# An attention block with a quantised FFN: weight scales by head group, FFN rows split as they are unpacked, the first stage and the hand-over in another order

## The chip, the cores and the metric

One core of one Trainium2 chip. The metric is the time of one execution on the device, in microseconds (us). PE is TensorE, DVE VectorE, ACT ScalarE, POOL GpSimd, SP SyncE, which here only issues DMAs. Before: 1314.32 us, the median of 3 runs (1313.18 to 1314.89).

## What is computed

```python
xn = layernorm(x)                                  # x: (2, 1024, 1024) fp32, no weights
q, k, v = (xn @ w for w in (wq, wk, wv))           # 32 heads of 32, each w 1024 x 1024
q, k = rotary(q), rotary(k)                        # even and odd elements of a head
p = softmax(causal(q @ k.T / sqrt(32)))            # per batch and head: 64 pairs
low, high = W_q & 15, W_q >> 4                     # 4-bit weights, interleaved
w = (interleave(low, high) - zero) * scale         # groups of 64: zero, scale each
out = x + (p @ v) @ wo + xn @ w.T
```

## The kernel before

Every fp32 operand of a large matmul is split into a high and a low fp16 half, and a product is three matmuls (high x high, high x low, low x high) into one bank. A weight is first multiplied by a power of two (`w_up`) taken from the matrix's largest absolute value: a maximum per slab on DVE, an all-reduce over partitions on POOL, then five small steps on DVE (`pow2_scales`, L181).

One core runs three stages one after the other; each engine has its own hand-written order, and semaphores tie them together.

**First stage** (`norm_*`, L268 to L623). 16 tiles of 128 tokens. Per tile: statistics on DVE (L445, two instructions a tile), square root on ACT, inverse on DVE (L457 to L462), `normal` on ACT (L368: x normalised; L373: high half), low half on POOL (L355; tiles 0 and 1 on DVE, L468), transposes on PE (L584, 8 for each half), stores to `xnT` by ACT (L378) and DVE (L473). The halves have two buffers. Statistics are taken for groups of 2, 2, 2, 2, 4, 4 tiles (`GROUPS1`). Beside this, V of the first batch (tiles 0 to 7): tile 0 in fp32 from the raw weight (L570), tiles 1 to 7 as 48 matmuls each (L591 to L593) with Wv split into `wslot` by ACT (L388) and DVE (L484), evacuated by ACT (L394) and DVE (L492). DVE also reduces Wq and Wk whole, in 8 slabs (`slab_max`, L501): one scale each for all heads.

**The products** (`qk_*`, L625 to L1157). 32 products, n = 8g + m: head group g (8 heads, 256 columns), m = 0 to 3 for Wq and 4 to 7 for Wk over four blocks of 512 tokens. Each is 48 matmuls (L1148 to L1150) into banks 2(n%2) and 2(n%2)+1, so product n+2 waits for rotation n (`s_pr`). DVE's pass n rotates product n (L1025 to L1028), takes the low half of rotated product n-1 (L1005), and then does what the tables put into it: a weight split (`split`, L1013, after ACT's high half, L962), an unpacking (L1043 to L1049), a maximum of Wo (L1054), the low half of a job (L1079). POOL combines the rotated parts (L953, L954). ACT's pass n takes the high halves (L988); then it waits for the low half of n, which DVE makes in its pass n+1, issues four stores of product n (L822), and does the high half of job n (L971). Here "pass n" is that of DVE; ACT's work that it waits for in pass n is the rest of ACT's n-1.

A job makes one of 16 row blocks of the FFN's weight (8) and of Wo (8) into halves for `w_scr`. Before: unpacked FFN rows go to DRAM (`wf_raw`), their maximum is taken, both scales are ready in pass 13, and jobs 0 to 15 run one a pass from 14 to 29, each with its load. Wq's part of group g+1 is split in pass 8g+4, Wk's part of g in pass 8g (with group 0's Wk in pass 0). SP issues loads and stores in one order, each issue behind its waits (`qk_sync`). Five segments of the first scores lie in each product from 27 on (L771).

**The attention** (`attn_*`, L1159 to L1640). 64 pairs, each some 11.5 us of PE: score segments for row maxima two pairs ahead (L771), scores with the maximum subtracted in the matmul (L1509), exponentials (L1364), halves, products with V, and one "piece" (24 matmuls, L233 to L235) of V of batch 1, the FFN or the output. A pair's first scores wait for its row maxima, which PE transposes (L778), ACT and DVE halve (L810, L802) and SP moves into a row of `q_st` (`max_rows`, L1163). SP's order at the start:

```python
            max_rows(0)

            for n in (NGRP * CH - 2, NGRP * CH - 1):
                ...
                        chunk_out(sp, n, part, ab, src[:, n % 2, ab])
                if n == NGRP * CH - 2:
                    store_piece(0)
            for n in range(PAIRS):
                if n + 3 < PAIRS:
                    load_qk(sp, n + 3)
```

## Time and profile before

| | |
|---|---|
| median of 3 runs | 1314.32 us (1313.18 to 1314.89) |
| the profiled execution | 1315.12 us, its span 1313.2 us |
| PE busy | 1270.7 us (97%), 10712 matmuls |
| DVE, ACT, POOL busy | 983.1 (75%), 758.1 (58%), 838.6 us (64%) |
| mean granted clock of PE | 0.991 |

The span is the time from the first to the last instruction. Busy time is read against it; PE is the busiest engine by far, so its idle time is what there is to explain: the list of waits names for each group of instructions which engine or DMA ended the idle time ahead of it. A timeline gives an instruction or a run of equal ones with start and duration, and in brackets the idle time before it. Matmuls overlap, and a single one of 512 columns is shown as 0.38 us where they follow each other every 0.216 us. A granted clock of 1.00 is 2.4 GHz, 0.50 is 1.2 GHz.

### The profile page before, as it was taken

The numbers are of one execution on the slowest core, as the hardware profiler recorded it, in microseconds if no ns is written. First come the engines' busy times: TensorE is split into PE (matmuls) and PEld (weight loads), VectorE is DVE, ScalarE is ACT, GpSimd is POOL, SyncE is SP. The second block draws the span as 40 slices with busy tenths as digits, with TensorE's granted clock in tenths as the row PEclk, the third lists the DMA queues.
The fourth block names the chain that finished last, engine by engine and source line by source line (L and its number), as shares of the span: only waits on it lengthen the run. The fifth ranks groups of instructions, "written<-read, shape, count | busy, mean of one in ns | idle before, by whom it ended". The sixth has DMA issues, their size and how long they took to land.

```text
span 1313.2 us, 28666 instructions
## 1 busy us (share of the span) xinstructions
PE 1270.7 (97%) x10712; PEld 698.8 (53%) x10712; DVE 983.1 (75%) x2253; ACT 758.1 (58%) x1303; POOL 838.6 (64%) x568
## 2 busy tenths in 40 slices
PE   6987999999999998999999999999999999999998
PEld 3444444444444444665566566566555665655543
DVE  7675489886556776888888888888888888888221
ACT  5555111112222146888887878878878877877600
POOL 1232133324334236998999999999999999999700
PEclk9988999999999998999999999999999999999999
DMA  7746965633646446576753333343484465432241
GB/s 276 264 131 132 202 190 169 199 121 111 221 149 184 136 118 71 67 116 109 98 149 123 98 114 98 100 153 125 119 197 127 118 173 108 112 93 70 71 142 55
DMA packets 177481, 177.52 MB, mean 135 GB/s; under 512 B 75712, under 2 KB 133056, under 8 KB 177344
## 3 DMA queue, kind: packets, MB, share of 16 engines
q1 hardware_dynamic: 161024, 159.96, 46.4%
q10 hardware_dynamic: 16320, 15.73, 3.7%
q8 instruction: 86, 1.41, 0.5%
q14 instruction: 51, 0.42, 0.1%
HBM read 108.13 MB, written 59.90 MB: 128 GB/s over the span
## 4 chain that ended last, share of the span: by engine, by line
PE 72%; DVE 14%; ACT 4%; issue 4%; DMA 2%; ACTq 2%; POOL 1%; SPq 1%; POOLq 0%; DVEq 0%
PE bank L233 9%; PE bank L234 9%; PE bank L235 9%; PE bank L1509 8%; PE bank L771 8%; PE bank L1148 5%; PE bank L1150 5%; PE bank L1149 5%; PE bank L1537 5%; PE bank L1538 5%; DVE arena L791 3%; DVE arena L1005 2%; ACTq L822 1%; DVE arena L1433 1%; DMA arena<-in_L_attn_wv 1%
## 5 line engine op out<-in xcount | busy, mean ns | idle before, releaser
L1289 POOL TENSOR_TENSOR arena<-arena 128x768 f16<-128x768 f32 x384 | 627.6, 1662 | 66.8 <-DVE arena L1433 61.4
L1364 ACT ACTIVATE arena<-bank 128x512 f32<-128x512 f32 x448 | 262.9, 587 | 73.4 <-PE bank L1509 72.6
L788 DVE CUSTOM_DVE_ANT_0 bank<-bank,arena 128x128 f32<-128x128 f32 (+3 forms) x512 | 241.8, 500 | 75.0 <-PE bank L771 75.0
L1371 ACT ACTIVATE arena<-arena 128x768 f16<-128x768 f32 (+1 forms) x320 | 248.3, 776 | 6.1
L233 PE MATMUL bank<-wslot,xnT_h 128*128 128x512 f16 x640 | 243.3, 380 | 1.4 <-ACT xnT_l L1348 1.2
L234 PE MATMUL bank<-wslot,xnT_h 128*128 128x512 f16 x640 | 242.1, 378 | 0.0
L235 PE MATMUL bank<-wslot,xnT_l 128*128 128x512 f16 x640 | 242.1, 378 | 0.0
L1509 PE MATMUL bank<-arena 98*128 98x128 f16 (+3 forms) x1152 | 221.2, 273 | 6.3 <-DMA arena<-arena 5.0
L771 PE MATMUL bank<-arena 96*128 96x512 f16 (+3 forms) x768 | 221.6, 327 | 5.5 <-DVE arena L791 5.5
L953 POOL TENSOR_TENSOR arena<-arena 128x512 f32<-128x512 f32 x32 | 52.0, 1624 | 227.0 <-DVE arena L1028 220.0
L1148 PE MATMUL bank<-xnT_h,arena 128*128 128x512 f16 x512 | 194.0, 379 | 0.1
L1150 PE MATMUL bank<-xnT_h,arena 128*128 128x512 f16 x512 | 194.0, 379 | 0.0
L1149 PE MATMUL bank<-xnT_l,arena 128*128 128x512 f16 x512 | 194.0, 379 | 0.0
L791 DVE TENSOR_REDUCE arena<-bank 128x1 f32<-128x512 f32 x256 | 169.2, 682 | 22.4 <-PE bank L771 22.4
L1537 PEld LDWEIGHTS bank<-arena 128*128 128x128 f16 x2304 | 160.4, 96 | 30.3
L1538 PE MATMUL bank<-arena 128*128 128x65 f16 x2304 | 176.2, 192 | 0.0
L1537 PE MATMUL bank<-arena 128*128 128x65 f16 x2304 | 175.9, 194 | 0.0
L1538 PEld LDWEIGHTS bank<-arena 128*128 128x128 f16 x2304 | 151.5, 98 | 30.2
L1509 PEld LDWEIGHTS bank<-arena 98*128 98x128 f16 x1152 | 92.9, 97 | 70.8 <-ACT arena L1364 11.3
L1364 ACT ACTIVATE arena<-arena 128x512 f32<-128x512 f32 x128 | 79.6, 622 | 66.6 <-DVE arena L1426 66.5
L235 PEld LDWEIGHTS bank<-wslot,xnT_l 128*128 128x128 f16 x640 | 61.6, 96 | 77.1 <-issue 0.6
L988 ACT ACTIVATE arena<-arena 128x512 f16<-128x512 f32 x64 | 36.9, 618 | 111.5 <-issue 66.3
(122 smaller groups left out, 1678.0 us busy)
## 6 DMA issues: line engine op xcount, KB each, us to landing
arena<-v_scr SPq DMA_DIRECT2D x64, 130.0 KB, 2.5
arena<-in_L_attn_x SPq DMA_DIRECT2D x16, 512.0 KB, 8.5
q_scr<-arena ACTq DMA_DIRECT2D x64, 128.0 KB
w_scr<-arena SPq DMA_DIRECT2D x32, 256.0 KB, 2.2
arena<-q_scr SPq DMA_DIRECT2D x64, 128.0 KB, 2.6
arena<-k_scr SPq DMA_DIRECT2D x64, 128.0 KB, 2.5
wslot<-w_scr SPq DMA_DIRECT2D x16, 512.0 KB, 4.4
arena<-in_L_attn_x SPq DMA_DIRECT2D x32, 256.0 KB, 3.1
```

The costliest lines, as they stand in the source:

```text
L233: pe.matmul(acc[:], xnT_h[:, c, at], w_h, start=(c == 0), stop=False)
L234: pe.matmul(acc[:], xnT_h[:, c, at], w_l, start=False, stop=False)
L235: ins = pe.matmul(acc[:], xnT_l[:, c, at], w_h, start=False, stop=(c == IC - 1))
L771: pe.matmul(segment_bank(cnt)[:, 0:w], q_st[0:KR, k, t * P:(t + 1) * P], k_st[0:KR, k, k0:k0 + w], start=True, stop=True).then_inc(s_a, 1)
L1148: pe.matmul(acc[:], qk_wh[:, w, c, ab], hi, start=(c == 0), stop=False)
L1149: pe.matmul(acc[:], qk_wh[:, w, c, ab], lo, start=False, stop=False)
L1150: ins = pe.matmul(acc[:], qk_wl[:, w, c, ab], hi, start=False, stop=(c == IC - 1))
L1289: nc.gpsimd.tensor_tensor(p_l[:, n % 2, cs], p32[:, cs], p_h[:, n % 2, cs], ALU.subtract).then_inc(s_lop, 1)
L1364: act.activation(p32[:, 512 * u:512 * u + 512], src, ACT.Exp, scale=scale).then_inc(s_exp, 1)
L1509: ins = pe.matmul(acc[:, col:col + tiles * P], k_st[0:KR + 2, k, kt * P:(kt + 1) * P], q_st[0:KR + 2, k, t * P:(t + tiles) * P], start=Tru ...
L1537: pe.matmul(acc, p_h[:, n % 2, at:at + P], v, start=(kt == 0), stop=False)
L1538: ins = pe.matmul(acc, p_l[:, n % 2, at:at + P], v, start=False, stop=(kt == t))
```

## The change

1. **Scales of Wq and Wk by head group.** The whole-matrix maxima go. Each group's 256 columns of Wq and Wk are loaded, reduced by `raw_max`, all-reduced and scaled on their own (group 0 in the first stage, group g in passes 8g-7, 8g-6 and 8g-4), and the exponential has a scale for each group. Wq's part of group g+1 is split in pass 8g+6.
2. **The FFN's scale by a bound.** It comes from |zero x scale| and |(zero - 15) x scale| (`bound`, pass 1), not from the unpacked rows.
3. **FFN rows split as unpacked.** `wf_raw`, its stores and loads and the four maxima's work on the rows go; a job takes the row block that lies in `wa[a]`. Jobs lie in passes 5 to 24 (`JOBS_AT`), unpackings in 5 to 23.
4. **First stage.** x tile 0 in two halves, statistics tile by tile and then by two, three buffers for the halves, `normal` and high half as separate steps, transposes of two tiles within each tile's matmuls, tiles 0 and 1's low halves on POOL; group 0's Wq split in step 6 (ACT) and 7 (DVE).
5. **Hand-over.** SP moves pair 1's row maxima before it stores the last two K products and V piece 0; V pieces get a third buffer.

The core of the diff:

```diff
+        xh = [words(at, 512).bitcast(F16).rearrange("p (a e) -> p a e", a=2) for at in (24704, 25216, 26752)]
+        xl = [words(at, 512).bitcast(F16).rearrange("p (a e) -> p a e", a=2) for at in (25728, 26240, 27264)]
+        wa = [words(23616, 1024), words(26752, 1024)]
+        zs = words(26752, 256).rearrange("p (k n) -> p k n", k=2)
+        zs_out = words(27008, 256).rearrange("p (k n) -> p k n", k=2)
+        job_out = words(24656, 2048).bitcast(F16).rearrange("p (k r n) -> p k r n", k=2, r=2)
...
+        GROUPS1 = [(0, 1), (1, 1)] + [(t, 2) for t in range(2, TT, 2)]
...
+        def raw_max(dve, g, w):
+            dve.wait_ge(s_raw[w], 32 * (g + 1))
+            return nc.vector.tensor_reduce(wmx[:, QK[g] + w:QK[g] + w + 1], qk_raw[:, w], AX.XY, ALU.max,
+                                           apply_absolute_value=True)
...
+            x_low(0)
+            x_low(1)
             pool.wait_ge(s_wmax, 1)
-            pool.partition_all_reduce(w_absmax[:, 2:3], wmx[:, 4:5], P, RMAX).then_inc(s_wall, 1)
-            pool.wait_ge(s_xl, 2)
-            for t in range(2, TT):
-                if t == 14:
-                    pool.wait_ge(s_bgm, 9)
-                    pool.partition_all_reduce(w_absmax[:, 0:2], wmx[:, 13:15], P, RMAX).then_inc(s_all2, 1)
-                pool.wait_ge(s_xh, t + 1)
-                wait(pool, s_tr, 2 * (t - 1))
-                nc.gpsimd.tensor_tensor(xl[:, t % 2], xt[:, t % 8].rearrange("p (e a) -> p a e", a=2), xh[:, t % 2],
-                                        ALU.subtract).then_inc(s_xl, 1)
+            pool.partition_all_reduce(w_absmax[:, WV:WV + 1], wmx[:, WV:WV + 1], P, RMAX).then_inc(s_wall, 1)
+            for t in range(2, 10):
+                x_low(t)
...
+            pool.wait_ge(s_gm, 1)
+            pool.partition_all_reduce(w_absmax[:, QK[0]:QK[0] + 2], wmx[:, QK[0]:QK[0] + 2], P, RMAX).then_inc(s_gall, 1)
+            for t in range(10, TT):
+                x_low(t)
...
+            stat(4)
+            for c in range(4, IC):
                 wv_low(c)
             v_low(0)
-            slab = 0
-            for k in range(1, 8):
-                transposed(2 * k)
-                transposed(2 * k + 1)
-                if k == 1:
-                    variance(2)
-                if k < 7:
-                    if 2 * k + 2 in FIRST_OF:
-                        inverse(FIRST_OF[2 * k + 2])
-                else:
-                    for ab in range(2):
-                        dve.wait_ge(s_qwh, ab + 1)
-                        ins = nc.vector.scalar_tensor_tensor(
-                            qk_wl[:, 0, :, ab, :], qk_raw[:, 0].rearrange("p c (m a) -> p a c m", a=2)[:, ab],
-                            w_up[:, 0:1], qk_wh[:, 0, :, ab, :], ALU.mult, ALU.subtract)
-                    ins.then_inc(s_qwl, 1)
-                v_low(k)
-                for n in range(SLABS_AT.get(k, 0)):
-                    slab_max(slab)
-                    slab += 1
-                if 2 * k + 4 in FIRST_OF:
-                    variance(FIRST_OF[2 * k + 4])
-                if k == 5:
-                    dve.wait_ge(s_bgm, 8)
-                    for w in range(2):
-                        ins = nc.vector.tensor_reduce(wmx[:, 13 + w:14 + w], wmx[:, 5 + 4 * w:9 + 4 * w], AX.X, ALU.max)
-                    ins.then_inc(s_bgm, 1)
-                if k == 6:
-                    dve.wait_ge(s_all2, 1)
-                    pow2_scales(dve, chain, 0, 2)
-                    chain(nc.vector.tensor_tensor(exp_scale[:], w_down[:, 0:1], w_down[:, 1:2], ALU.mult))
-                    nc.vector.tensor_scalar(exp_scale[:], exp_scale[:], 1.0 / (QK_SCALE * XN_SCALE) ** 2,
-                                            float(HD) ** -0.5, ALU.mult, ALU.mult).then_inc(s_up2, 1)
+            transposed(2)
+            stat(5)
+            variance(3)
+            inverse(3)
+            for t in range(2, 8):
+                v_low(t - 1)
+                if t == 7:
+                    dve.wait_ge(s_xl, 12)
+                    split_low(dve, 0, 0)
+                transposed(2 * t - 1)
+                if t == 5:
+                    dve.wait_ge(s_gall, 1)
+                    pow2_scales(dve, chain, QK[0], QK[0] + 2)
+                    group_scale(dve, chain, 0).then_inc(s_up, 1)
+                if t < 7:
+                    stat(2 * t + 2)
+                    stat(2 * t + 3)
+                    variance(t + 2)
+                    inverse(t + 2)
+                transposed(2 * t)
+                if t == 3:
+                    raw_max(dve, 0, 0)
+                    raw_max(dve, 0, 1).then_inc(s_gm, 1)
+            transposed(15)
+            v_low(7)
...
+                        if n == 0 and c == 3:
+                            transposes(2 * t - 1)
+                        if n == 0 and c == IC - 1:
+                            ins.then_inc(s_v, 1)
+                            transposes(2 * t)
+                        if t == 7 and n == 1 and c == 3:
+                            transposes(15)
+                ins.then_inc(s_v, 1)
...
-        UNPACK_AT = {2: (0, 0), 3: (0, 1), 5: (1, 0), 6: (1, 1), 8: (2, 0), 9: (2, 1), 11: (3, 0), 12: (3, 1)}
...
-        MAX_AT, SCALE_AT, FIRST_JOB, IDENT_AT, CONST_AT = 12, 13, 14, 15, 25
...
+        UNPACK_AT = {5: (0, 0), 7: (0, 1), 11: (1, 0), 13: (1, 1), 15: (2, 0), 19: (2, 1), 21: (3, 0), 23: (3, 1)}
+        WO_MAX_AT = {3: 0, 4: 1, 9: 2, 10: 3}
+        RAW_MAX_AT = {n: (g, w) for g in (1, 2, 3) for w, n in enumerate((8 * g - 7, 8 * g - 6))}
+        SCALE_AT = {8 * g - 4: g for g in (1, 2, 3)}
+        SCALE_COLUMNS = {1: (QK[1], FFN + 1), 2: (QK[2], WO + 1), 3: (QK[3], PART)}
+        BOUND_AT, IDENT_AT, CONST_AT = 1, 26, 25
+        JOBS_AT = {5: [(0, 0)], 7: [(1, 0)], 11: [(0, 1)], 13: [(1, 1)], 14: [(None, 0)], 15: [(0, 2)], 16: [(None, 1)],
+                   17: [(None, 2)], 18: [(None, 3)], 19: [(1, 2), (None, 4)], 20: [(None, 5)], 21: [(0, 3)],
+                   22: [(None, 6)], 23: [(1, 3)], 24: [(None, 7)]}
+        JOB = [job for n in sorted(JOBS_AT) for job in JOBS_AT[n]]
+        JOBS = len(JOB)
+        FFN_JOBS = 15
...
-            def store_unpacked(k):
-                for a in range(2):
-                    wait(sp, s_unp, 2 * k + a + 1)
-                    sp.dma_start(wf_raw[4 * a + k], wa[:, a]).then_inc(s_was, 16)
...
+            next_raw(1, 0)
+            wait(sp, s_tr, 2 * TT)
+            for i, table in enumerate((w_zero, w_scale)):
+                sp.dma_start(zs[:, i], table.rearrange("g (r n) -> (g r) n", n=P)).then_inc(s_zs, 16)
             store_v(sp, 1)
-            wait(sp, s_bgm, 8)
+            next_raw(1, 1)
+            wait(sp, s_wl, IC)
+            wait(sp, s_v, 2)
             load_wo(0)
-            load_raw(1)
             sp.wait_ge(s_vw0[1], 16)
             load_unpack(0)
             load_wo(1)
-            store_unpacked(0)
+            load_wo(2)
+            store_job(0)
+            next_raw(2, 0)
             load_unpack(1)
-            load_wo(2)
+            store_job(1)
+            next_raw(2, 1)
             load_wo(3)
-            store_unpacked(1)
+            load_wo_chunk(0)
+            load_wo_chunk(1)
+            store_job(2)
             load_unpack(2)
-            load_job(0)
-            load_raw(2)
-            store_unpacked(2)
-            load_unpack(3)
-            load_job(1)
-            store_unpacked(3)
-            for j in range(JOBS):
-                if j == 2:
-                    load_raw(3)
+            for j in range(3, JOBS):
                 store_job(j)
-                if j + 2 < JOBS:
-                    load_job(j + 2)
-                if j == 9:
+                if j == 3:
+                    next_raw(3, 0)
+                if j == 5:
+                    next_raw(3, 1)
+                if j == 8:
+                    load_unpack(3)
+                if JOB[j][0] is None and JOB[j][1] + 2 < IC:
+                    load_wo_chunk(JOB[j][1] + 2)
+                if j == FFN_JOBS - 1:
...
+                    wait(act, s_ps, g * CH)
+                    split_high(act, g, 1)
+                elif m == 6 and g + 1 < NGRP:
+                    wait(act, s_ps, g * CH + TC)
+                    split_high(act, g + 1, 0)
...
-                if FIRST_JOB <= n < FIRST_JOB + JOBS:
-                    job_high(n - FIRST_JOB)
+                for job in JOBS_AT.get(n, ()):
+                    job_high(JOB.index(job))
...
+                    scales(SCALE_AT[n])
+                if m == 0:
+                    split_low(dve, g, 1)
+                elif m == 6 and g + 1 < NGRP:
+                    split_low(dve, g + 1, 0)
+                for job in JOBS_AT.get(n - 1, ()):
+                    job_low(JOB.index(job))
...
+                if n == BOUND_AT:
+                    bound()
+                if n in RAW_MAX_AT:
+                    rg, rw = RAW_MAX_AT[n]
+                    ins = raw_max(dve, rg, rw)
                 if n in WO_MAX_AT:
                     wo_max(WO_MAX_AT[n])
-                if n == MAX_AT:
-                    two_maxima()
-                if n == SCALE_AT:
-                    two_scales()
-                if FIRST_JOB < n <= FIRST_JOB + JOBS:
-                    job_low(n - FIRST_JOB - 1)
+                    if WO_MAX_AT[n] == 3:
+                        dve.wait_ge(s_wom, 4)
+                        ins = nc.vector.tensor_reduce(wmx[:, WO:WO + 1], wmx[:, PART:PART + 4], AX.X, ALU.max)
+                if n in RAW_MAX_AT and RAW_MAX_AT[n][1] == 1:
+                    ins.then_inc(s_gm, 1)
...
-            max_rows(0)
-            for n in (NGRP * CH - 2, NGRP * CH - 1):
+            def last_of_k(n):
...
+                if n == 0:
+                    last_of_k(NGRP * CH - 2)
+                    last_of_k(NGRP * CH - 1)
+                    store_piece(0)
...
+            scales = [act.alloc_register(f"exp_scale_bits{g}") for g in range(NGRP)]
+            for g in range(NGRP):
+                act.reg_load(scales[g], exp_scale[0:1, g:g + 1].bitcast(I32))
```

Left out: names and columns of the scale arrays, the loads' helpers, ACT's new order in the first stage (as the text above has it), `bound`, and the V buffers.

## Rows read from the trace of the kernel before

**Rows 1.** PE's waits, whole execution: what waited, for what: us in total, times, longest.

```profile
PE bank L584 <- POOL arena L355: 13.6, 8, 8.4
PE bank L562 <- ACT arena L368: 10.4, 1, 10.4
...
PE bank L1509 <- DMA arena<-arena: 5.0, 1, 5.0
```

**Rows 2.** DVE in order of time (start us, us, line, operation, idle before): two rotations.

```profile
145.45 0.69 DVE L1025 TENSOR_TENSOR arena<-bank,arena 128x512 f32<-128x512 f32 x1 [5.75 <-PE bank L1150]
...
155.81 0.69 DVE L1025 TENSOR_TENSOR arena<-bank,arena 128x512 f32<-128x512 f32 x1 [7.88 <-PE bank L1150]
```

**Rows 3.** DVE, passes 19 and 20: their rotations, a split, the next pass.

```profile
343.46 0.69 DVE L1025 TENSOR_TENSOR arena<-bank,arena 128x512 f32<-128x512 f32 x1
...
353.24 0.68 DVE L1025 TENSOR_TENSOR arena<-bank,arena 128x512 f32<-128x512 f32 x1
...
362.92 2.74 DVE L1013 SCALAR_TENSOR_TENSOR arena<-arena,w_up 128x512 f16<-128x512 f32 x4 [4.93 <-ACT arena L962]
...
366.77 0.69 DVE L1025 TENSOR_TENSOR arena<-bank,arena 128x512 f32<-128x512 f32 x1
```

**Rows 4.** ACT, pass 19: its DMA issues (ACTq) and a job's high half.

```profile
348.24 2.44 ACTq L822 DMA_DIRECT2D q_scr<-arena  x4
350.86 1.15 ACT L971 ACTIVATE arena<-arena,w_up 128x1024 f16<-128x1024 f32 x1 [7.60 <-issue]
```

**Rows 5.** POOL, pass 20: its second rotation instruction.

```profile
357.40 1.71 POOL L954 TENSOR_TENSOR arena<-arena 128x512 f32<-128x512 f32 x1
```

**Rows 6.** DVE: a maximum of a slab, and an unpacking's first operation twice.

```profile
160.49 2.27 DVE L1054 TENSOR_REDUCE fmx<-arena 128x1 f32<-128x2048 f32 x1
...
170.85 1.75 DVE L1043 TENSOR_SCALAR arena<-arena 128x1024 int32<-128x1024 int32 x1
...
283.17 0.69 DVE L1045 TENSOR_SCALAR arena<-arena 128x1024 int32<-128x1024 int32 x1
```

**Rows 7.** PE in order of time, first stage: start us, us, line, operation, idle before.

```profile
12.18 8.19 PE L570 MATMUL bank<-arena 128*128 128x512 f32 x16
...
22.49 7.08 PE L570 MATMUL bank<-arena 128*128 128x512 f32 x16
29.41 0.38 PE L591 MATMUL bank<-wslot,xnT_h 128*128 128x512 f16 x1
...
52.78 1.50 PE L584 MATMUL bank<-ident,arena 128*128 128x128 f16 x24
...
126.11 1.89 PE L584 MATMUL bank<-ident,arena 128*128 128x128 f16 x16 [8.37 <-POOL arena L355]
...
134.89 0.38 PE L1148 MATMUL bank<-xnT_h,arena 128*128 128x512 f16 x1
```

**Rows 8.** PE by stretch: us, busy, then the granted clock (PEclk), DMA.

```profile
128.00:130.00 2.00, 1.80 (x12) 0.50 0.00 0
484.00:490.00 6.00, 5.76 (x38) 1.00 0.82 87
500.00:502.00 2.00, 2.00 (x6) 0.50 0.20 50
```

**Rows 9.** DVE: the first statistics, of two tiles.

```profile
4.39 2.56 DVE L445 BATCH_NORM_STATS2 stats<-arena 128x6 f32<-128x512 f32 x4 [4.39 <-DMA arena<-in_L_attn_x]
```

**Rows 10.** PE in order of time, pairs 0 and 1 of the attention.

```profile
483.40 0.39 PE L1509 MATMUL bank<-arena 98*128 98x512 f16 x1 [1.21 <-ACT arena L1364]
...
497.33 0.61 PE L1509 MATMUL bank<-arena 98*128 98x512 f16 x1 [4.97 <-DMA arena<-arena]
```

**Rows 11.** DVE, pair 0: the low half of pair 1's maxima.

```profile
486.38 0.28 DVE L802 SCALAR_TENSOR_TENSOR arena<-bank,arena 8x128 f16<-8x128 f32 x1 [0.40 <-ACT arena L810]
```

**Rows 12.** SP, pair 0: it issues pair 1's maxima.

```profile
489.77 1.42 SPq L1163 DMA_DIRECT2D arena<-arena  x2
```

**Rows 13.** DMA issues, products' first half: line, KB each, median us to landing.

```profile
arena<-in_L_attn_wq SPq DMA_DIRECT2D x4, 512.0 KB, 10.9
```

More of the change, by code:

```diff
@@ L324, in norm_sync, with wv_used @@
-            load_slab(7)
-            store_v(sp, 0)
+            def wv_used(c):
+                wait(sp, s_wl, c)
+                if c < IC:
+                    wait(sp, s_vfirst, c)
+                else:
+                    wait(sp, s_v, 2)
+            for k in range(2):
+                sp.dma_start(xt[:, 0, 512 * k:512 * k + 512], x_tiles[0][:, 512 * k:512 * k + 512]).then_inc(s_x0[k], 16)
+            load_x(1)
+            for j in range(4):
+                sp.dma_start(w_raw[:, 2 * j:2 * j + 2, :], wv_rows(j)).then_inc(s_wv[j], 16)
@@ L497, in v_low @@
                         ALU.mult, ALU.subtract).then_inc(s_vl0, 1)
[L499 to L505 removed]
+            for t in range(2):
+                stat(t)
+                variance(t)
+                inverse(t)
@@ L516, in norm_dve @@
             transposed(0)
             transposed(1)
-            wv_low(1)
-            wv_low(2)
-            inverse(1)
-            for c in range(3, IC):
+            stat(2)
+            stat(3)
+            variance(2)
+            dve.wait_ge(s_wall, 1)
+            pow2_scales(dve, chain, WV, WV + 1)
+            nc.vector.tensor_scalar(v_first_scale[:], w_up[:, WV:WV + 1], V_SCALE, None, ALU.mult).then_inc(s_wup, 1)
+            inverse(2)
+            for c in range(4):
+                wv_low(c)
@@ L558, in norm_pe @@
+            transposed(15)
+            v_low(7)
         def norm_pe(pe):
@@ L598, in norm_pe @@
             first_transposes(1)
-            for c in range(4):
+            for c in range(IC):
                 first_chunk(c)
-            transposes(0)
-            transposes(1)
-            for c in range(4, IC):
-                first_chunk(c)
+                if c == 3:
+                    transposes(0)
+                    transposes(1)
             pe.wait_ge(s_th, 2)
@@ L720, in build @@
         s_vh = sem("v_high_ready")
-        s_vw = [sem(f"v_written{k}") for k in range(2)]
+        s_vw = [sem(f"v_written{k}") for k in range(3)]
         s_xf = [sem(f"addend_loaded{k}") for k in range(3)]
@@ L837, in load_v @@
             wait(sp, s_pv, QT * (n - 3))
-            for k in range(2):
-                if n < H:
+            if n < H:
+                for k in range(2):
                     wait(sp, s_vw0[k], 16)
-                else:
-                    wait(sp, s_vw[k], 16 * V_PIECES // 2)
+            else:
+                for k in range(3):
+                    wait(sp, s_vw[k], 16 * len(range(k, V_PIECES, 3)))
             v_all = v_scr.rearrange("b h t p c -> (b h) t p c")[n].rearrange("t p c -> p t c")
@@ L1455, in evacuate @@
                 if y_use == 0:
-                    wait(dve, s_vw[yb], 16 * V_PIECES // 2)
+                    wait(dve, s_vw[yb], 16 * len(range(yb, V_PIECES, 3)))
                 wait(dve, s_yw[yb], 16 * y_use)
```

422 lines of the change are left out of this document (192 added, 230 removed).

## The prediction

> **What bounds the kernel now.** I read the page's busy times first (the table above): TensorE (PE) is busy in 97% of the span, so there is little to win but its idle time and its slow time. PE's waits come next [rows 1]: 13.6 us for the low halves of x that POOL computes, 10.4 us before the first instruction, and 5.0 us for a DMA. No wait lies inside the 32 products of Wq and Wk (from 134.89 us to the attention): that stage is bound by PE, and product follows product every 10.36 us, as VectorE's (DVE's) waits for the first two show [rows 2]. But being hidden there says nothing of the margin, so the third thing to read is the chain of DVE, ScalarE (ACT) and POOL behind one product [rows 3 to 6].
>
> **First stage: to the first product at 134.89 us.** One tile of V is 48 matmuls, as many as a product, so 10.36 us; 24 transposes take 1.50, 0.16 of it the last one's drain, so 0.056 us each and 0.9 for a tile's 16; the fp32 product of tile 0 takes 8.0 and 6.9 us. Tile 1 begins at 29.41 [rows 7]. If nothing stalled, tiles 1 to 7 (72.5 us) and the transposes of x tiles 2 to 15 (14 x 0.9 = 12.6 us) would end at 114.5, not 134.9; the 20 us are the gaps, the longest 8.37 us, and the low clock after them (still 0.50 at 128 to 130, after PE resumed at 126.11) [rows 7, 8].
> The change removes 8 slab maxima from DVE, 2.27 us each like the one of the same size shown [rows 6], spreads the statistics over pairs of tiles, gives the halves of x a third buffer and computes each pair well ahead. I laid the new order out with durations of before. Tile 0 alone needs 1.28 us less of statistics (2.56 for two) [rows 9]: PE starts near 8.8. DVE reduces the four slabs of Wv until 20.4, stores two transposed tiles (1.3), takes two statistics (2.5 + 0.4) and five scale steps (1.1): Wv's scale is there at 25.6. PE ends tile 0 at 27.4, starts tile 1 at 28.0, waits 1.4 us for the low half of row block 4 (ACT puts 2.4 us of tile 2 before it), and ends it near 40.7. From there each of the six steps has 12.14 us of PE (a tile and two transposed tiles, 10.36 + 1.8). ACT and DVE need about 11.5 us for a step's ring (V out 1.8, store 0.6, two statistics 2.9, inverse 1.5, four ACT passes 4.7), so PE leads it, with 1.5 to 2.3 us in hand for the second low half. Two short waits at the first step (1.2) and one at the end (1.6: transposed tile 13 is stored by DVE only behind the split of Wq's group 0, 2.7 us) remain. 40.7 + 72.8 + 0.9 + 2.8 = 117.2; I take 117.5 for the first product of Wq. **Gain 17.4 us.** Bounds: 114.4 without those waits, 121 if the ring of ACT and DVE leads by 0.6 us in each step.
>
> **The products: what a DVE pass costs.** A pass n is: rotate product n (2.40 us), then the low part of the rotated product n-1 (to 4.7). Only then may ACT send out product n-1: its four stores take 2.44 us of its queue, to 7.4. Then comes a job's high half (1.15, to 8.55), and DVE ends with the low half (1.2): 9.78 us from 343.46 to 353.24 [rows 3, 4]. With a weight split in the pass, ACT does the job, then the split; DVE's split ends 12.4 us after the pass began and the pass 13.53 (353.24 to 366.77) [rows 3]. Before, a pass with a job holds nothing else, only 3 of 32 passes hold job and split, and a split is due four products later. PE needs rotation n only for product n+2, so DVE may be 10.36 - 2.48 = 7.9 us late.
> The change puts more into these passes. Unpacking costs 4.3 us beside POOL (1.75 + 1.26 + 1.26) and 3.2 us after it (0.72 + 1.26 + 1.26); a maximum 2.2 [rows 6]. And the split for the next group moves from pass 4 of 8 to pass 6, due two products later.
> Product 8: pass 6 starts as product 6 ends. The split is ready 12.4 us on, PE is ready after 10.36. PE waits 2.1 us. Passes 7 to 13 (9.0, 13.5, 9.1, 11.0, 9.0, 9.8, 9.0) then leave DVE on time again at pass 14, with 0.9 us in hand.
> From pass 14 to the split due at product 24: split + job 13.53; job + unpack 13.02; split + job 13.53; job + maximum 11.98, twice; job + unpack 13.02; two jobs 10.98; job + unpack 13.02; and in pass 22 the split at 12.4. Sum 113.5 us. PE needs 9 x 10.36 = 93.2 from the end of product 14 to the start of product 24. It waits **20.3 us** more: 2.1 at product 16, 0.6, 1.6, 2.6 and 0.6 at 20 to 23, and some 12.7 us at 24. After so long a gap the clock will be half for about 4.5 us (126.1 to past 130, and 497.3 to 502) [rows 7, 8, 10]; product 24 is then 2.3 us longer. Behind it DVE is still late by 4 to 7 us, and the head start of the two score passes absorbs that: 2.3 us in all. **Loss 2.1 + 20.3 + 2.3 = 24.7 us.** Bounds: 20 (passes that overlap by some 0.5 us each) and 29 (DVE enters pass 14 late by 3, or loads come late).
> What disappears is hidden work: the store and load of unpacked rows is off DVE and ACT, and in their chain it cost nothing. Its cover was PE; now SP's queue has fewer issues, but each job's store holds it until the low half is there. The loads queued behind (group weights, Wo chunks, unpack inputs) are issued 13 us or more ahead of use between passes 14 and 22.
> A rule can be weighed here. The first operation of an unpacking takes 1.75 us while POOL rotates and 0.69 us when POOL idles [rows 6], and I count the three in question at 0.69, since POOL ends 5.9 us into the pass (359.1 against 353.24) and they begin at 9.8 [rows 3, 5]. The Trainium skill (SBUF — State Buffer, "SBUF: two separate sides") calls the port pair shared by the two engines an exclusive lock, held for a whole instruction. By that rule, should POOL run late into them, three more waits of 1.06 us would make the loss 27.9 us; the trace agrees with it on the pair of rows.
>
> **The hand-over.** PE waits 1.2 us for the first exponentials, since DVE runs late to the end, and 4.97 us before pair 1 [rows 10]. That wait ends with the row maxima of pair 1. DVE has them at 486.66, SP issues them only at 489.77, behind the stores of the last K products, and they land at 497.3 among that traffic [rows 10 to 12]. Then PE runs at 0.50 until about 502 [rows 8], which loses half of 4.7 us, 2.3. The change puts these maxima ahead of the K stores. They would be issued some 4 us into pair 0, and in a quiet queue land by about 8; pair 0 ends at about 9.7. The last passes no longer hold jobs, so DVE is on time again. Late next are the K stores, needed only for pair 24, and the store of V piece 0, which the third buffer of V pieces covers (without it ACT would wait some 5 us for it). **Gain 5.0 + 2.3 + 1.2 = 8.5, taken as 8.0 us**, as the maxima may still come a little late; bounds 5.0 (the longer wait alone) and 8.5.
> The exponent scale by head group is three more registers read once; pair by pair the attention is unchanged and costs nothing more. The small reductions and all-reduces of each group (0.2 to 1.3 us) lie before PE's stall only where the pass waits for ACT anyway.
>
> **The sum.** 1315.12 us is the profiled execution's own time (span 1313.2, 1.9 around it); the median of the runs is 1314.32, 0.8 lower. 1315.1 - 17.4 + 24.7 - 8.0 = 1314.4, so 1313.6 against the median: two gains given back by a new stall.
>
> **The rivals.**
> 1. The products are never held up, that is, the longer passes overlap in a way that my chain misses. For it: no wait in the products before. Against it: every pass length is measured, and each link is a semaphore in the code. 1314.3 - 17.4 - 8.0 = 1288.9 us. Chance 0.12.
> 2. Slower: loads enter the chain. SP issues in order behind job stores; when a Wo chunk or group load reaches DVE or ACT late between passes 14 and 22, each us goes straight into product 24's start, since nothing there has slack. For it: a group's loads take 10.9 us to land in this stage [rows 13]. Three loads 3 us late: 1322.6. It decides from 0.9 us on, the margin at pass 14. Chance 0.22.
> 3. The clock falls already at the 2.1 us gap before product 8. Rows: none after a gap of 1.21 us (1.00 from 484 to 490), half after 4.97 and 8.37 us [rows 7, 8, 10]. Price 2.3 us, as passes 7 to 9 follow PE: 1315.9. The Trainium skill (TensorE: Matmul & The Clock Gate, "Part 1: The HAM clock gate") has the throttled state as the default that activity releases; by that rule a gap can cost the clock too. Chance 0.12.
> 4. The first stage has no wait left (114.4) and the hand-over gives 8.5: 1310.0. Chance 0.12.
> Forecast: 0.42, own range 1308 to 1320.
>
> **Numbers.** A measurement of this kernel tells about 0.2% (2.6 us) from no change: 1311.7 to 1316.9. Faster: rival 1 0.12, rival 4 0.09, 0.13 of the forecast = 0.34. Same: 0.22 + 0.03 + 0.06 + 0.03 = 0.34. Slower: rival 2 0.19, rival 3 0.06, forecast 0.07 = 0.32. The range leaves out rival 1 and the far ends: 1305 (1314.3 - 20.5 + 20 - 8.5) to 1325 (1314.3 - 13.9 + 29 - 5.0 = 1324.4, with rival 2 inside).
>
> **What would show it.** First product of Wq at 117.5 (114 to 121). PE's waits for the low split of Wq (after ACT's) before products 8, 16 and 24, of 2.1, 2.1 and about 12.7 us, and small ones for the rotation products between. Passes 15 to 22 of 11 to 13.5 us. No DMA wait before pair 1. I am wrong if PE's clock and waits are clean from product 14 to 24, or if a DMA releases DVE there.

## The result and the profile after

The changed kernel takes 1331.62 us (median of 4 runs, 1326.35 to 1334.77) against 1314.61 us of the kernel before beside it: ratio 1.0127, interval 1.0093 to 1.0161. It is slower by 17 us; 1313.6 had been forecast, and the range ended at 1325. One of the 10 runs of e1 took 1881.13 us at a granted clock of 0.656, and its ratio leaves that one out.

The page of the profile after, busy times:

```profile
span 1330.3 us, 28708 instructions
...
PE 1270.7 (96%) x10712; PEld 697.9 (52%) x10712; DVE 979.9 (74%) x2282; ACT 758.9 (57%) x1306; POOL 842.3 (63%) x574
```

PE still bounds the kernel; a loss must again be its waits or its clock. The profiled execution took 1332.06 us, its span is 1330.3, 17.1 above the 1313.2 of before. I cut each span in three: the start of the first product of Wq, the stretch from there to the first matmul of the attention (its row follows below), and the rest.

| us | before | forecast | after | difference after - before |
|---|---|---|---|---|
| first product starts | 134.9 | 117.5 | 127.8 | -7.1 (forecast -17.4) |
| products | 346.3 | 371.0 | 367.4 | +21.1 (forecast +24.7) |
| attention to the end | 832.1 | 824.1 | 835.1 | +3.1 (forecast -8.0) |

PE's waits of after, to be read beside [rows 1]:

```profile
PE bank L1191 <- DVE arena L313: 12.2, 1, 12.2
PE bank L594 <- ACT arena L390: 8.4, 1, 8.4
PE bank L616 <- POOL arena L357: 6.9, 2, 5.5
PE bank L1557 <- DMA arena<-arena: 6.9, 1, 6.9
...
PE bank L1191 <- issue: 4.5, 2, 2.3
PE bank L623 <- DVE wslot L526: 4.0, 2, 2.1
PE bank L1191 <- DVE arena L1065: 2.4, 2, 2.1
```

L1191 is a product, L313 the low half of the weight split: the waits inside the products are new. L623 is a product of V, L526 the low half of Wv. POOL's wait is halved, not gone, and the DMA wait, forecast to go, is longer. PE in order of time: the low half of x tile 10; the products 8, 16 and 24; the first matmul of the attention; pair 2.

```profile
95.13 1.03 PE L616 MATMUL bank<-ident,arena 128*128 128x128 f16 x8 [5.46 <-POOL arena L357]
...
212.98 0.38 PE L1191 MATMUL bank<-xnT_h,arena 128*128 128x512 f16 x1 [2.13 <-issue]
...
298.37 0.38 PE L1191 MATMUL bank<-xnT_h,arena 128*128 128x512 f16 x1 [2.35 <-issue]
...
396.40 0.58 PE L1191 MATMUL bank<-xnT_h,arena 128*128 128x512 f16 x1 [12.23 <-DVE arena L313]
...
495.19 0.38 PE L1557 MATMUL bank<-arena 98*128 98x512 f16 x1
...
524.70 0.61 PE L1557 MATMUL bank<-arena 98*128 98x512 f16 x1 [6.86 <-DMA arena<-arena]
```

The clock behind the longest of them (us, PE busy, granted clock, DMA share, GB/s), the counterpart of [rows 8]:

```profile
396.00:398.00 2.00, 1.60 (x4) 0.50 0.00 0
398.00:400.00 2.00, 2.00 (x8) 0.67 0.39 131
400.00:402.00 2.00, 2.00 (x11) 1.00 0.00 0
```

**The DVE chain** reads as the prediction laid it out [rows 3]. The first rows of the passes 14, 15 and 16, the job's low half of pass 15 that waits 3.77 us for ACT, and pass 22 with its split:

```profile
285.70 0.69 DVE L1062 TENSOR_TENSOR arena<-bank,arena 128x512 f32<-128x512 f32 x1 [1.41 <-PE bank L1193]
...
299.38 0.68 DVE L1062 TENSOR_TENSOR arena<-bank,arena 128x512 f32<-128x512 f32 x1
...
306.83 1.28 DVE L1116 SCALAR_TENSOR_TENSOR arena<-arena,w_up 128x1024 f16<-128x1024 f32 x1 [3.77 <-ACT arena L1015]
...
311.15 0.68 DVE L1062 TENSOR_TENSOR arena<-bank,arena 128x512 f32<-128x512 f32 x1
...
383.95 0.68 DVE L1062 TENSOR_TENSOR arena<-bank,arena 128x512 f32<-128x512 f32 x1
...
393.56 2.74 DVE L313 SCALAR_TENSOR_TENSOR arena<-arena,w_up 128x512 f16<-128x512 f32 x4 [4.86 <-ACT arena L305]
```

From pass 14 to the split's end in pass 22 it is 396.3 - 285.7 = 110.6 us; forecast 113.5. PE needs 93.2 and has no other way. Passes 14 to 21 last 13.68, 11.77, 13.48, 10.85, 11.92, 12.84, 10.86 and 12.85 us.

**What the prediction did not see** stands on POOL. The order of time there, kernel after: the low halves of tiles 8 and 9, group 0's maximum over the partitions, the low halves of tiles 10 and 11.

```profile
72.76 2.14 POOL L357 TENSOR_TENSOR arena<-arena 128x1024 f16<-128x1024 f32 x1 [7.11 <-ACT arena L401]
75.07 2.14 POOL L357 TENSOR_TENSOR arena<-arena 128x1024 f16<-128x1024 f32 x1 [0.18 <-ACT arena L401]
84.10 0.37 POOL L376 PARTITION_ALL_REDUCE w_absmax<-wmx  x1 [6.89 <-issue]
92.98 4.17 POOL L357 TENSOR_TENSOR arena<-arena 128x1024 f16<-128x1024 f32 x2 [8.50 <-issue]
```

The row of the maximum says 0.37 us, but POOL does nothing else from 77.21 to 92.98: 15.8 us. DVE's maxima had been ready at 75.2, tile 10's high half at 84.2, so its low half began some 8.8 us later than its input allowed. The same pattern was there to be read in the kernel before, and it is what its 8.37 us wait [rows 7] was:

```profile
108.86 2.15 POOL L355 TENSOR_TENSOR arena<-arena 128x1024 f16<-128x1024 f32 x1 [0.16 <-ACT arena L373]
116.78 0.37 POOL L352 PARTITION_ALL_REDUCE w_absmax<-wmx  x1 [5.77 <-issue]
123.96 4.18 POOL L355 TENSOR_TENSOR arena<-arena 128x1024 f16<-128x1024 f32 x2 [6.81 <-issue]
```

### The profile page after: what moved, and what is told of

The parts are those of the page before. It is cut to its first block, busy times and chain, and to the rows that moved or that the text cites. A ratio compares the mean times of both kernels' runs of the same rounds, so it can differ in the third digit from the quotient of the medians.

```text
span 1330.3 us, 28708 instructions
## 1 busy us (share of the span) xinstructions
PE 1270.7 (96%) x10712; PEld 697.9 (52%) x10712; DVE 979.9 (74%) x2282; ACT 758.9 (57%) x1306; POOL 842.3 (63%) x574
## 4 chain that ended last, share of the span: by engine, by line
PE 76%; DVE 11%; issue 5%; ACT 3%; DMA 2%; ACTq 2%; POOL 1%; SPq 1%; POOLq 0%; DVEq 0%
PE bank L241 9%; PE bank L242 9%; PE bank L243 9%; PE bank L814 8%; PE bank L1557 8%; PE bank L1191 6%; PE bank L1192 6%; PE bank L1193 6%; PE bank L1585 5%; PE bank L1586 5%; DVE arena L834 2%; ACTq L865 2%; DVE arena L1052 1%; PE bank L623 1%; PE bank L624 1%
## 5 line engine op out<-in xcount | busy, mean ns | idle before, releaser
L1191 PE MATMUL bank<-xnT_h,arena 128*128 128x512 f16 x512 | 194.7, 380 | 19.1 <-DVE arena L313 12.2
```

The source lines that it names most:

```text
L1191: pe.matmul(acc[:], qk_wh[:, w, c, ab], hi, start=(c == 0), stop=False)
```

## The experiments

All start from the changed kernel unless they say otherwise. Ratios are to the kernel before, run beside them. The changed kernel's own interval is 1.0093 to 1.0161: e1, e8, e9, e11 and e12 stand clear of it, while those of e2, e3, e4, e6 and e10 overlap it, so what is said of these rests on the rows of one execution each. The three parts of a span vary too: the first product of kernels that leave the first stage alone starts at 124.8 to 127.8, and the attention of the six kernels with the changed kernel's hand-over takes 832.2 to 837.8 us.

**e1: the order inside a DVE pass.** With the unpack, the bound, the group maxima and Wo's maxima move too, as they stand.

```diff
+                if n in UNPACK_AT:
+                    unpack(*UNPACK_AT[n])
...
                 if m == 0:
                     split_low(dve, g, 1)
...
                 for job in JOBS_AT.get(n - 1, ()):
                     job_low(JOB.index(job))
-                if n in UNPACK_AT:
-                    unpack(*UNPACK_AT[n])
```

> The changed kernel, with one thing moved: in each DVE pass of the products the unpack, the bound and the maxima stand ahead of the weight splits and the jobs' low halves, so that DVE has work while ScalarE issues its four stores. Theory (the products are held by DVE waiting 3.8 us in a pass for the job's high half): passes 15, 19, 21, 23 lose their 3.1 us and 17, 18 their 2.3 us behind the wait, the 12.2 us wait at product 24 vanishes or shrinks to about 2 (the split's own, as at 8 and 16), the stretch from the first product to the attention's entry falls from 367.4 to 352 to 356, and the time from 1331.6 to 1316 to 1321. Rival (the passes are long by their work, wherever it stands, or by SBUF contention): the stretch stays at 364 to 368 and the time within 3 us of 1331.6.

Measured: 1317.6 us, ratio 1.0028 (1.0013 to 1.0043); products 355.4 us. The 12.2 us wait is gone; what is left is the split's own:

```profile
PE bank L1191 <- issue: 7.2, 3, 2.8
```

Passes with a job and something else now last 8.7 to 11.2 us, and only those with a split 13.5. DVE's idle 3.8 us behind ACT's stores was the cost, not its work.

**e2: the split two passes earlier.** On ACT and DVE:

```diff
-                elif m == 6 and g + 1 < NGRP:
+                elif m == 4 and g + 1 < NGRP:
```

> The changed kernel, with the next group's Wq split in the passes 4, 12 and 20 in place of 6, 14 and 22, as many products ahead of their use as the kernel before has. Theory: the waits of 2.1 to 2.3 us at the products 8 and 16 vanish, since those are the split's alone; of the late chain pass 14 drops out, the slack of about 8 us that DVE has on PE still runs out by pass 20 and 8 to 9 us are left at products 20 to 24; stretch 355 to 359, time 1320 to 1324. If the late chain is not DVE's but the split's alone, all waits go: stretch 346 to 349, time 1311 to 1314. If neither, no change.

Measured: 1330.16 us, ratio 1.0135 (1.0118 to 1.0152); products 364.0 us. The waits before 8 and 16 went as expected, but 14.3 us stay in six waits for rotations. Passes 4, 12 and 20 are also those of a group's maximum over the partitions on POOL, which the rotation and then the split wait for: they last 14.41, 14.42 and 16.20 us, where pass 20 with its two jobs and no split took 10.86 in the changed kernel. Pass 20, from its first row to that of pass 21:

```profile
354.49 0.68 DVE L1062 TENSOR_TENSOR arena<-bank,arena 128x512 f32<-128x512 f32 x1
...
364.09 4.28 DVE L313 SCALAR_TENSOR_TENSOR arena<-arena,w_up 128x512 f16<-128x512 f32 x4 [4.66 <-ACT arena L305]
368.30 2.47 DVE L1116 SCALAR_TENSOR_TENSOR arena<-arena,w_up 128x1024 f16<-128x1024 f32 x2
370.69 0.68 DVE L1062 TENSOR_TENSOR arena<-bank,arena 128x512 f32<-128x512 f32 x1
```

My expectation had left that out. It is why e8 takes the passes 5, 13 and 21.

**e3: the K stores into SP's idle time.**

```diff
             for n in range(PAIRS):
...
+                if n == 0:
+                    last_of_k(NGRP * CH - 2)
+                    last_of_k(NGRP * CH - 1)
                 if n + 1 < PAIRS:
                     max_rows(n + 1)
                 if n == 0:
-                    last_of_k(NGRP * CH - 2)
-                    last_of_k(NGRP * CH - 1)
                     store_piece(0)
```

> The changed kernel, with the eight stores of the last two K products issued ahead of pair 1's maximum rows, where SP is idle from 487.4 to 499.6 us in the trace. Theory (SP's queue and the burst of stores and loads at 501 to 518 us make pair 2's rows late): the 6.9 us wait on a DMA before pair 2 falls to 0 to 3, pair 1 starts no later than 506, the attention part falls from 835.1 to 829 to 832, the time by 3 to 6. Rival (the stores only move the stall): a wait of 3 to 5 us before pair 1 as in the kernel before, time within 2 us of 1331.6.

Measured: 1325.27 us, ratio 1.0101 (1.0084 to 1.0118); no DMA wait at pair 1 or 2 (2.1 us in two later ones), attention 828.7 us. SP's queue in the changed kernel, with what it issues late, is the answer: pair 1's rows, the K stores, the V stores, four loads of pair 4, two of them shown, and one of V for pair 3; then pair 2's rows. The last low half of K was ready at 492.7, while SP stood from 487.4 to 499.58 behind its wait for pair 1's rows.

```profile
499.58 1.40 SPq L1207 DMA_DIRECT2D arena<-arena  x2
501.07 4.96 SPq L865 DMA_DIRECT2D k_scr<-arena  x8
506.08 3.72 SPq L1227 DMA_DIRECT2D v_scr<-arena  x2
509.91 4.84 SPq L874 DMA_DIRECT2D arena<-q_scr  x1
514.80 0.58 SPq L875 DMA_DIRECT2D arena<-q_scr  x1
...
519.07 1.43 SPq L1207 DMA_DIRECT2D arena<-arena  x2
```

PE had transposed pair 2's maxima at 509.03, and they leave at 519.07. The issue of one load took 4.84 us where it takes 0.5 in a quiet queue.

**e4: the low halves of tiles 10 and 11 by DVE.**

```diff
             pool.partition_all_reduce(w_absmax[:, QK[0]:QK[0] + 2], wmx[:, QK[0]:QK[0] + 2], P, RMAX).then_inc(s_gall, 1)
-            for t in range(10, TT):
+            pool.wait_ge(s_xl, 12)
+            for t in range(12, TT):
                 x_low(t)
...
             for t in range(2, 8):
+                if t == 5:
+                    x_low(10)
+                    x_low(11)
                 v_low(t - 1)
```

> The changed kernel, with the low halves of tokens' tiles 10 and 11 made by DVE, so that GpSimd has nothing else due while group 0's maximum over the partitions holds it (77.2 to 93.0 us). Theory: the wait of 5.46 us on the low half at 95 us vanishes with the half clock behind it, the first product of Wq starts at 118 to 121 in place of 127.8, and the time falls by 7 to 9. Rival (the low half is late through ScalarE or DVE's statistics, not through GpSimd): the first product starts at 126 to 129 and the time stays within 2 us of 1331.6. A second way to miss: GpSimd still holds tile 12, and 2 to 4 us of wait come at 105.

Measured: 1326.49 us, ratio 1.0117 (1.009 to 1.0145). The gap at 95 us and the half clock behind it are gone (clock 1.00 from 80 to 120 us), and the first product starts at 121.9, just outside the 118 to 121 expected. The gain was sized too high, since the untouched stage itself varies: in six profiled executions of kernels that leave it as it is, the first product starts at 124.8 to 127.8, and after's is the latest. In the rows the late half was POOL's; the time is 5 us lower, not the 7 to 9 expected, and by the ratios that is not clear of noise.

**e5: is it the instruction or the change of work?** The maximum is taken twice.

```diff
+            pool.partition_all_reduce(w_absmax[:, QK[3]:QK[3] + 2], wmx[:, QK[0]:QK[0] + 2], P, RMAX)
             pool.partition_all_reduce(w_absmax[:, QK[0]:QK[0] + 2], wmx[:, QK[0]:QK[0] + 2], P, RMAX).then_inc(s_gall, 1)
```

> The changed kernel, with group 0's maximum over the partitions taken twice in succession on GpSimd (the first into four bytes not used before). In the changed kernel it holds GpSimd for some 15.8 us (77.2 to 93.0) though its own row shows 0.37. Theory (the cost is in going over from tensor operations to this instruction and back): the second one adds 0.4 to 1.5 us, PE's gap at 95 us stays 3 to 7 us, and the profiled execution is within 4 us of 1332.1. Rival (each of them costs its 13 to 16 us): the low half of tile 10 comes at 105 or later, PE's gap is 16 us or more, and the time is up by 11 or more.

Measured: 1331.44 us, a single execution, its first product at 126.7. POOL in order of time:

```profile
83.17 0.37 POOL L376 PARTITION_ALL_REDUCE w_absmax<-wmx  x1 [6.49 <-issue]
83.46 0.43 POOL L377 PARTITION_ALL_REDUCE w_absmax<-wmx  x1
91.36 4.20 POOL L357 TENSOR_TENSOR arena<-arena 128x1024 f16<-128x1024 f32 x2 [7.47 <-issue]
```

The second one costs 0.4 us. What holds POOL is the idle time on either side, going over from tensor operations to this instruction and back. The Trainium skill (GPSIMD Engine Reference, "2.1 Instruction dispatch") says that the first call to a freshly loaded kernel pays a load of its code of about 6 us, which no profile instruction shows; the 5.8 to 6.9 us ahead of the maximum agree with it in size, and the rows show a like price on the way back, at each change. That this time is a load of code no run here shows.

**e6: no tensor operation ahead of Wv's maximum.** DVE makes x_low(0) and x_low(1) after the third slab; the scale of Wv stands ahead of stat(2).

```diff
             for j in range(4):
                 wv_max(j)
+                if j == 2:
+                    x_low(0)
+                    x_low(1)
...
-            stat(2)
-            stat(3)
-            variance(2)
             dve.wait_ge(s_wall, 1)
             pow2_scales(dve, chain, WV, WV + 1)
...
+            stat(2)
+            stat(3)
+            variance(2)
```

> The changed kernel, with the low halves of tiles 0 and 1 made by DVE between the third and the fourth slab of Wv, so that GpSimd has done no tensor operation before the maximum of Wv, and Wv's scale taken ahead of the statistics of tiles 2 and 3. Theory (GpSimd loses 5 us there in going over to the maximum, from the ready slab maxima at 20.5 to 25.56): the maximum starts within 1.5 us of the last slab's (about 22.8), Wv's scale is complete at 24 to 25 in place of 27.0, PE's waits of 1.9 and 2.1 us in tile 1 shrink to 2 in sum, the half clock at 38 to 41 us may go, and the first product of Wq comes 1 to 4 us earlier; time down by 1 to 4. Rival (the maximum simply costs 5 us after its input): it starts 5 us after the slab maxima, at 27.5 or later, tile 1 starts 1 to 3 us later than 29.7, and the time is up by 1 to 3.

Measured: 1328.83 us, ratio 1.0127 (1.0109 to 1.0146). POOL's row in e6:

```profile
23.07 0.38 POOL L370 PARTITION_ALL_REDUCE w_absmax<-wmx  x1 [19.78 <-DVE wmx L556]
```

It starts with its input (22.94), where in the changed kernel it started at 25.56, 5.0 us behind. So the mechanism held, but the first product did not come earlier: ACT begins Wv's split only at 28.18, since the deviation of tile 2 stands ahead of it and waits for the statistics I had moved back. A wait of 2.59 us at the start of tile 1 took the place, and the first product stays at 127.8.

**e7: the new hand-over order in the kernel before**, with its two buffers of V pieces.

```diff
             max_rows(0)
-            for n in (NGRP * CH - 2, NGRP * CH - 1):
...
-                if n == NGRP * CH - 2:
-                    store_piece(0)
             for n in range(PAIRS):
...
                     max_rows(n + 1)
+                if n == 0:
+                    last_of_k(NGRP * CH - 2)
+                    last_of_k(NGRP * CH - 1)
+                    store_piece(0)
```

> The kernel before, with only the new order of the hand-over: the maximum rows of pair 1 ahead of the last stores of K and of V piece 0. The forecast's view: the wait of 4.97 us before pair 1 goes with its half clock and nothing takes its place; the attention part falls from 832.05 to 824 to 827 us, the time to 1305 to 1308. Rival, after the changed kernel's trace: the stores and the loads of pair 4 then stand between SP and pair 2's rows, a wait of 4 to 7 us on a DMA comes before pair 2, and the time is within 2.5 us of 1312.8.

Measured: 1323.53 us, ratio 1.009 (1.0072 to 1.0107), attention 837.4 us: neither view. No DMA wait at either pair, but the store of V piece 0, now last, keeps its buffer, and PE stops for a piece of V:

```profile
503.73 0.61 PE L233 MATMUL bank<-wslot,xnT_h 128*128 128x512 f16 x1 [10.86 <-DVE arena L1451]
```

The prediction had priced a missing third buffer at some 5 us; it is 10.9. This run can't say what the order does without that.

**e10: the hand-over order undone**, everything else as changed.

```diff
             max_rows(0)
+            last_of_k(NGRP * CH - 2)
+            store_piece(0)
+            last_of_k(NGRP * CH - 1)
             for n in range(PAIRS):
...
-                if n == 0:
-                    last_of_k(NGRP * CH - 2)
-                    last_of_k(NGRP * CH - 1)
-                    store_piece(0)
```

> The changed kernel, with the hand-over back in the order of the kernel before: the stores of K 30, of V piece 0 and of K 31 ahead of pair 1's rows; the third V buffer stays. Forecast's view (the new order gains the wait before pair 1): a DMA wait of 4 to 6 us before pair 1 returns, none before pair 2, and the attention part is within 2 of the 835.1 us of the changed kernel, since the stall only changed places: time within 2.5 us of 1331.6. Rival (the new order did gain 5 to 8 us and something else lost it): attention 840 or more, time 1336 or more.

Measured: 1322.07 us, ratio 1.0087 (1.0069 to 1.0104). Both views fall: attention 825.65 us, with no DMA wait at pairs 1 and 2 and a single one of 0.5 us much later. SP in e10, from the stores of K 31 to pair 1's rows:

```profile
491.37 4.75 SPq L865 DMA_DIRECT2D k_scr<-arena  x4
496.22 0.52 SPq L874 DMA_DIRECT2D arena<-q_scr  x1
...
499.10 1.42 SPq L1207 DMA_DIRECT2D arena<-arena  x2
```

The rows leave 5.5 us into the attention (493.55 in e10), in the old order; before it was 8.6 (489.77 against 481.15 [rows 12]). DVE rotates the last product 10.2 us ahead of the attention here (483.39) and 6.1 in the kernel before (475.08), since the jobs end with pass 24. The rows thus put the end of the stall down to the freed passes; no run frees them alone. The new order, meant for the same stall, cost 9.5 us here (835.1 - 825.65), and 6.5 to 12.1 over the six kernels that have it.

**e8: all together**: the diffs of e1, e3, e4 and e6, and in place of e2's:

```diff
-                elif m == 6 and g + 1 < NGRP:
+                elif m == 5 and g + 1 < NGRP:
```

> The changed kernel, with the DVE passes in the order of e1, the next group's split in the passes 5, 13 and 21, the K stores ahead of pair 1's rows, and the low halves of tiles 0, 1, 10 and 11 by DVE. Theory: first product at 118 to 122; passes 13 to 24 never late by more than 5 us, so no wait inside the products and a stretch of 346 to 349 us; attention 828 to 832; with 1.9 us around the span 1295 to 1304, faster than both kernels. Rival (what is won in the products and at the start comes back in the hand-over, or the split in an unpack pass is as late as before): 1306 to 1312.

Measured: 1297.17 us, ratio 0.9887 (0.9869 to 0.9905). First product at 122.5, products 346.0, no PE wait among them, attention 827.2: the added work costs nothing once it stands in DVE's idle time and the split comes a pass earlier.

**e11: e8 without the moves in the first stage** (the diffs of e1 and e3, and `m == 5`).

> The changed kernel with the new pass order, the split in the passes 5, 13 and 21 and the K stores first, as e8, but with the first stage untouched. Theory (the parts add up): first product at 125 to 128 with the gap of 3 to 5.5 us behind GpSimd's maximum, products 346 to 348, attention 827 to 830, time 1299 to 1304, that is 3 to 6 above e8. Rival (the first stage's gap costs nothing in the end): 1296 to 1298.

Measured: 1300.4 us, ratio 0.9918 (0.9905 to 0.9932); first product at 125.7, products 346.0, attention 826.9. The moves in the first stage are worth 3.2 us.

**e9: e8 with Wv's split first.** On ACT, and likewise on DVE the four wv_low ahead of inverse(2) and the other four ahead of stat(4):

```diff
-            deviation(2)
             act.wait_ge(s_wup, 1)
             for c in range(4):
                 wv_high(c)
-            normal(2)
-            x_high(2)
+            deviation(2)
             for c in range(4, IC):
                 wv_high(c)
+            normal(2)
+            x_high(2)
             v_high(0)
```

> Kernel e8, with ScalarE's split of Wv ahead of the deviation and the normalising of tile 2, and DVE's low halves of Wv in the same order. In e8 Wv's scale is ready at 25.4 us but ScalarE begins the split at 28.45, because the deviation of tile 2 stands ahead of it and waits for DVE's statistics (28.14). Theory: the split begins at 25.5 to 25.8, tile 1 at 29.2 to 30.2 in place of 31.14, the second wait in tile 1 is 0.5 to 1.5 in place of 2.06, up to 2 us of new wait for the low half of tile 2; first product at 119 to 121.5 in place of 122.5, time 1293 to 1296.5. Rival (DVE's statistics pace tile 1 wherever ScalarE's work stands): first product within 0.8 of 122.5, time 1296 to 1298.5.

Measured: 1295.47 us, ratio 0.9883 (0.9868 to 0.9899), first product at 120.8. ACT in e9:

```profile
25.40 4.27 ACT L415 ACTIVATE wslot<-arena,w_up 128x1024 f16<-128x1024 f32 x4 [3.14 <-DVE v_first_scale L562]
```

**e12: e9 with the old hand-over**, e10's diff in place of e3's.

> Kernel e9 with the hand-over in the order of the kernel before (K 30, V piece 0 and K 31 stored ahead of pair 1's rows) in place of the K stores ahead of them. Theory (with DVE on time at the end of the products the old order has no stall, as in e10, where the attention took 825.65 us): attention 825 to 826.5 against 826.9 in e9, first product and products as in e9 (346 to 348), time 1293.5 to 1295.5. Rival (with DVE on time the order that decides is another: the late rows of pair 1 or the V piece's wait come back): attention 829 or more, time 1297 or more.

Measured: 1295.91 us, ratio 0.988 (0.9859 to 0.99); attention 828.05 against 826.9. Outside both expectations, and no difference from e9 that this can tell: with these passes, K stores that are issued before SP waits for pair 1's rows do as well in either order.

e9 and e8 beat both kernels, by 1.2 and 1.1% against the one before; their intervals overlap, so that e9 is ahead of e8 rests on the earlier first product.

## Why the prediction was wrong

**The sum.** Forecast -0.7 us (-17.4 + 24.7 - 8.0), measured +17.1. The 17.8 between are 10.3 from the first stage, 11.1 from the hand-over, less 3.6 from the products.

**The products: right in mechanism and place.** Loss 21.1 us, bounds 20 to 29. Waits of 2.1, 2.35 and 12.2 before 8, 16 and 24 stand where forecast (2.1, 2.1, 12.7), but those at 20 to 23 came to 2.4 instead of 5.4. Two passes were mis-sized by more than 1 us: 15 (job and unpack) took 11.77 in place of 13.02, and 17 (job and maximum) 10.85 in place of 11.98. In both, DVE's two low halves took 1.28 us instead of 2.35, and it was POOL's first combination beside them that took 2.25 instead of 1.65. Of the 2.0 us that the waits (19.1) leave of the loss, the half clock from 396.4 to about 399.3 makes some 1.5; the prediction had put it at 4.5 us long and 2.3 in cost. Rival 1, no hold at all, was true of the work and false of this order: e8 shows that, with the longer work and no wait. Rival 2, late loads, did not occur: no DMA released PE or DVE there. Rival 3 neither: the clock is 1.00 behind the gap of 2.13 us at product 8. The Trainium skill's port rule (SBUF — State Buffer, "SBUF: two separate sides") had added 3.2 us should POOL run late into the unpackings; it did not, their first operation takes 0.68 to 0.69 us in passes 15, 19, 21 and 23.

**The first stage: the failed step** is the sentence on the "small reductions and all-reduces of each group (0.2 to 1.3 us)", which prices them by their rows and gives the first stage's sum no term for group 0's, and with it the 1.5 to 2.3 us in hand for the second low half. Group 0's maximum holds POOL 15.8 us. I took the shown 0.37 us and skipped the idle time on both sides, though the 8.37 us gap before was made by it. In the changed kernel's own rows, PE's waits ahead of the first product are 19.3 us (8.4 at the start, 6.9 for POOL, 4.0 for Wv) against 13.0 forecast (8.8, 1.2, 1.4, and 1.6 for a low copy, which did not come): 6.3 more, of which POOL has 5.7. The half clock takes some 3.6: 1.9 behind POOL's gap (0.50 until 99), 1.7 between 30 and 50 us (0.88 and 0.95 there). That is 9.9 of the 10.3. By the experiments, of the 10.3 us 3.2 are the low halves of tiles 10 and 11 together with the changed start of tile 1 (e11 against e8), 1.7 the split of Wv behind tile 2's deviation (e8 against e9), 2.1 lie between two executions of the same stage (127.8 in after, 125.7 in e11), and 3.3 are left (120.8 in e9 against 117.5). PE's waits there in e9 (8.9 at the start, 1.6 for Wv, 2.2 for POOL, 1.6 and 1.0 for low copies) are 2.3 above those forecast; the other 1.0 stays open, no run tried it.

**The hand-over: the failed step** is "Late next are the K stores, needed only for pair 24", which lets them follow pair 1's rows at no cost. For pair 1 the step held: its rows left 4.4 us into the pair, as forecast, and there was no wait. I looked at that pair alone. They are needed late but issued early: nine more issues, the K stores and V piece 0's, came to stand in front of pair 2's rows. They left at 519.07, 10 us after PE had transposed them, and PE waited 6.86 us where nothing had been forecast. The gain is there (e10: 832.05 - 825.65 = 6.4 us, within 5.0 to 8.5), but by the rows it comes from the freed passes, which I named only in passing, and the order turned it into a loss of 3.1.

## What to carry to other kernels

Read the idle time on both sides of a short GpSimd row before pricing it: an instruction of 0.4 us that alternates with tensor operations can hold the engine for 15. When an issue is moved behind another, count what then stands in front of the next iteration's urgent transfer, not only of this one's. And when a pass grows past its period, ask first whether the engine works or waits in it: moving other work ahead of that wait took the products from 367.4 to 355.4 us (e1) without removing any.

## What was not expected of the hardware

GpSimd took 5.8 to 6.9 us from a tensor operation to a group's maximum over the partitions and 6.8 to 8.5 us back, in both kernels; two of them in a row cost 0.4 us more. With no tensor operation ahead of it, the maximum of Wv started as soon as its input was there (e6). A DMA issue on SP took 4.84 us in a crowded stretch against 0.50 in a quiet one. The clock behind gaps of 2 us goes either way: in e8 it is 1.00 from 30 to 48 us, across gaps of 2.72 and 2.06; in e4, behind gaps of 1.24 and 2.06 at the same place, it is (us, PE busy, clock, DMA share, GB/s)

```profile
38.00:39.00 1.00, 1.00 (x4) 0.60 1.05 414
39.00:40.00 1.00, 1.00 (x3) 0.50 1.00 197
```
